# A three-layer graph network with a sequence block and experts: the router in one pass, the last expert sum in one operation, and moved pieces

## The diff under test

The router's weights are split into a part rounded to fp32r and the rest, side by side in a new tile of 16 columns; the router's matmul takes tokens and weights as fp32r and writes 16 columns for each tile, and VectorE adds the two halves before it takes the maximum. ScalarE makes the high part ahead of the first group, VectorE the low part at step 8. The last tile's sum over the experts is one reduce into d_tok in place of three halvings. In all tables steps are changed; the two of the expert stage are shown.

```diff
 THIRD_TAIL = dict(
-    probs_1=0, copy_p1=1, values=2, divide=2, turn_y=4, copy_y=4, project=6, add_attention=7, rsqrt_3=7, residual=9,
-    scale_twice=12, turn_tokens=14, tokens_high=14, tokens_low=15, router=17, logits=17, first=24, second=28,
-    router_exp=45, gates=48)
+    probs_1=0, copy_p1=2, values=1, divide=0, turn_y=2, copy_y=3, project=7, add_attention=6, rsqrt_3=2, residual=5,
+    scale_twice=9, turn_tokens=13, tokens_high=14, tokens_low=14, router=18, logits=16, first=21, second=26,
+    router_exp=45, gates=51)
 
 
 LAST = dict(
-    last_layer=1, h_tokens=1, rsqrt_0=1, h_residual=2, x_rsqrt_0=2, normalise_0=4, x_norm_0=4, turn_0=6, scale_0=6,
-    mixer_in=7, copy_xc=7, convolve=7, silu_z=8, silu_xc=9, skip=9, turn_xc=10, copy_tok=10, running_sums=11, gate_y=11,
-    mixer_out=13, add_mixer=13, square_1=13, rsqrt_1=13, add_x=14, normalise_1=17, turn_1=19, scale_1=19, fc1_a=20,
-    fc1_b=21, gelu_a=21, gelu_b=21, fc2=25, add_mlp=24, square_2=24, rsqrt_2=24, x_rsqrt_2=25, normalise_2=28,
-    x_norm_2=28, turn_2=31, scale_2=31, qk_0=32, qk_1=32, rotate_0=32, rotate_1=33, fold=35, keys_a=35, keys_b=35,
-    make_values=36, copy_values=36, scores_0=38, scores_1=39, mask_0=39, mask_1=40, shift_0=41, shift_1=42, exp_0=45,
-    exp_1=45, probs_0=48, probs_1=48, copy_p0=48, copy_p1=48, values=50, divide=50, turn_y=52, copy_y=52, project=53,
-    add_attention=53, rsqrt_3=53, residual=54, scale_twice=56, turn_tokens=58, tokens_high=58, tokens_low=59,
-    router=61, logits=61, first=67, router_exp=67, second=69, gates=71)
+    last_layer=1, h_tokens=1, rsqrt_0=1, h_residual=1, x_rsqrt_0=1, normalise_0=4, x_norm_0=1, turn_0=6, scale_0=4,
+    mixer_in=7, copy_xc=6, convolve=6, silu_z=7, silu_xc=9, skip=11, turn_xc=10, copy_tok=11, running_sums=11,
+    gate_y=10, mixer_out=13, add_mixer=12, square_1=13, rsqrt_1=12, add_x=19, normalise_1=15, turn_1=19, scale_1=19,
+    fc1_a=20, fc1_b=21, gelu_a=21, gelu_b=21, fc2=23, add_mlp=24, square_2=24, rsqrt_2=24, x_rsqrt_2=28,
+    normalise_2=29, x_norm_2=29, turn_2=31, scale_2=31, qk_0=32, qk_1=32, rotate_0=29, rotate_1=31, fold=34,
+    keys_a=33, keys_b=36, make_values=35, copy_values=36, scores_0=39, scores_1=42, mask_0=39, mask_1=42,
+    shift_0=42, shift_1=43, exp_0=45, exp_1=45, probs_0=48, probs_1=48, copy_p0=46, copy_p1=48, values=50,
+    divide=48, turn_y=51, copy_y=51, project=53, add_attention=53, rsqrt_3=46, residual=55, scale_twice=56,
+    turn_tokens=58, tokens_high=58, tokens_low=58, router=62, logits=61, first=61, router_exp=65, second=69,
+    gates=72)
...
@@ -331,6 +331,7 @@
         w1_l = sb("w1_l", [P, NHID], F32R)
         w3_l = sb("w3_l", [P, NHID], F32R)
 
+        router_w = sb("router_w", [P, 2 * NE], F32R)
         r_a = sb("r_a", [P, TILES])
         r_b = sb("r_b", [P, TILES])
         r_c = sb("r_c", [P, TILES])
@@ -390,6 +391,7 @@
         f_ready, h_read, squared, scaled = lanes("f_ready"), lanes("h_read"), lanes("squared"), lanes("scaled")
         x_ready, x_added, skipped = lanes("x_ready"), lanes("x_added"), lanes("skipped")
         resid_ready = sem("resid_ready")
+        router_high, router_low = sem("router_high"), sem("router_low")
         e_summed, silu_ready, hh_ready, eo_summed, eo_gated, out_ready, stored = (
             sem("e_summed"), sem("silu_ready"), sem("hh_ready"),
             sem("eo_summed"), sem("eo_gated"), sem("out_ready"), sem("stored"))
@@ -749,10 +751,12 @@
 
             def router(g):
                 pe.wait_ge(f_ready[g % LANES], g // LANES + 1)
+                if g == 0:
+                    pe.wait_ge(router_low, 1)
                 for k in range(GT):
                     j = g * GT + k
-                    mm = pe.matmul(ps[:, bank_of(g), k * NE:(k + 1) * NE], f_r[:, j * P:(j + 1) * P].bitcast(F32),
-                                   w("router"), start=True, stop=True)
+                    mm = pe.matmul(ps[:, bank_of(g), k * 2 * NE:(k + 1) * 2 * NE], f_r[:, j * P:(j + 1) * P],
+                                   router_w[:], start=True, stop=True)
                 mm.then_inc(lg_summed[g % LANES], 1)
 
             def bank_read(g, name):
@@ -1071,6 +1075,7 @@
                     act.wait_ge(tail_loaded, 16)
                     act.wait_ge(pad_zero, 1)
                     act.wait_ge(vb_ones, 2)
+                    act.activation(router_w[:, 0:NE], w("router"), ACT.Copy).then_inc(router_high, 1)
                 if at["scale_0"] == s:
                     norm_scale(0, g, w("ln1_w"), w("ln1_b"))
                 if at["copy_xc"] == s:
@@ -1573,10 +1578,11 @@
             def router_logits(g):
 
                 l, largest = own(lg, g), r_a[:, tiles_of(g)]
-                logits = ps[:, bank_of(g), 0:GT * NE].rearrange("p (j e) -> p j e", e=NE)
+                parts = ps[:, bank_of(g), 0:GT * 2 * NE].rearrange("p (j a e) -> p j e a", a=2, e=NE)
                 dve.wait_ge(lg_summed[g % LANES], g // LANES + 1)
-                link(dve.tensor_reduce(largest, logits, AX.X, ALU.max))
-                dve.tensor_tensor(l, logits, bcast(largest, NE), ALU.subtract).then_inc(lg_ready[g % LANES], 1)
+                link(dve.tensor_reduce(l, parts, AX.X, ALU.add))
+                link(dve.tensor_reduce(largest, l, AX.X, ALU.max))
+                dve.tensor_tensor(l, l, bcast(largest, NE), ALU.subtract).then_inc(lg_ready[g % LANES], 1)
 
             def router_first(g):
 
@@ -1672,6 +1678,10 @@
                 if s == 1:
                     link(dve.tensor_tensor(bc[:], w("ssm_b"), w("ssm_c"), ALU.mult))
                     link(dve.tensor_reduce(bcs[:], bc[:], AX.X, ALU.add))
+                if s == 8:
+                    dve.wait_ge(router_high, 1)
+                    dve.tensor_tensor(router_w[:, NE:], w("router"), router_w[:, 0:NE].bitcast(F32),
+                                      ALU.subtract).then_inc(router_low, 1)
                 if s + 2 < REST:
                     for k in range(NG):
                         pieces(k, s + 2)
@@ -1703,13 +1713,10 @@
                     weigh(c, 1)
                 for k in range(NG if j >= LAG else 0):
                     pieces(k, REST + j - LAG)
-            half = NE * C // 2
-            while half >= C:
-                dve.wait_ge(eo_gated, TILES)
-                link(dve.tensor_tensor(eo[:, 1, 0:half], eo[:, 1, 0:half], eo[:, 1, half:2 * half], ALU.add))
-                half //= 2
+            dve.wait_ge(eo_gated, TILES)
+            link(dve.tensor_reduce(d_tok[:, TILES - 1, :], eo[:, 1, :].rearrange("p (e c) -> p c e", e=NE), AX.X, ALU.add))
             dve.wait_ge(resid_ready, NG)
-            dve.tensor_tensor(y_tok[:, TILES - 1, :], eo[:, 1, 0:C], h_tok[:, TILES - 1, :], ALU.add).then_inc(last_ready, 1)
+            dve.tensor_tensor(y_tok[:, TILES - 1, :], d_tok[:, TILES - 1, :], h_tok[:, TILES - 1, :], ALU.add).then_inc(last_ready, 1)
```

More of the change, by code:

```diff
@@ L107 @@
     running_sums=17, gate_y=18, mixer_out=19, add_mixer=20, square_1=21, rsqrt_1=21, add_x=22, normalise_1=23,
[L108 to L111, removed]
@@ L112 @@
-    copy_p1=49, values=50, divide=51, turn_y=52, copy_y=53, project=53, add_attention=54, rsqrt_3=54,
-    residual=55, scale_twice=57, turn_tokens=58, tokens_high=59, tokens_low=59, router=60, logits=61,
-    router_exp=62, first=61, second=63, gates=65)
-SECOND_GROUP = dict(
[L118 to L127, removed]
@@ L130 @@
-THIRD_GROUP = dict(
[L131 to L138, removed]
+    turn_1=24, scale_1=25, fc1_a=25, gelu_a=26, fc1_b=27, gelu_b=28, fc2=29, add_mlp=30, square_2=31, rsqrt_2=31,
@@ new lines @@
+    x_rsqrt_2=32, normalise_2=33, x_norm_2=33, turn_2=34, scale_2=35, qk_0=35, rotate_0=36, qk_1=37, rotate_1=38,
+    fold=39, keys_a=40, keys_b=40, make_values=41, copy_values=42, scores_0=42, mask_0=43, scores_1=44, shift_0=44,
+    mask_1=45, exp_0=45, probs_0=46, shift_1=46, copy_p0=47, exp_1=47, probs_1=48, copy_p1=49, values=50, divide=51,
+    turn_y=52, copy_y=53, project=53, add_attention=54, rsqrt_3=54, residual=55, scale_twice=57, turn_tokens=58,
+    tokens_high=59, tokens_low=59, router=60, logits=61, router_exp=62, first=61, second=63, gates=65)
@@ new lines @@
+SECOND_GROUP = dict(
+    last_layer=49, h_tokens=49, rsqrt_0=48, h_residual=49, x_rsqrt_0=49, normalise_0=51, x_norm_0=56, turn_0=53,
+    scale_0=53, mixer_in=57, copy_xc=57, silu_z=58, convolve=57, silu_xc=60, skip=61, turn_xc=61, copy_tok=61,
+    running_sums=62, gate_y=62, mixer_out=65, add_mixer=68, square_1=69, rsqrt_1=69, add_x=70, normalise_1=70,
+    turn_1=71, scale_1=72, fc1_a=74, gelu_a=75, fc1_b=77, gelu_b=77, fc2=78, add_mlp=78, square_2=78, rsqrt_2=79,
+    x_rsqrt_2=86, normalise_2=81, x_norm_2=89, turn_2=84, scale_2=85, qk_0=85, rotate_0=85, qk_1=87, rotate_1=87,
+    fold=89, keys_a=90, keys_b=91, make_values=93, copy_values=93, scores_0=95, mask_0=95, scores_1=97, shift_0=97,
+    mask_1=97, exp_0=98, probs_0=100, shift_1=100, copy_p0=102, exp_1=102, probs_1=103, copy_p1=104, values=105,
```

(12 more changed lines are left out.)

## What the kernel has to compute

```python
flat = _rmsnorm(x, ln2_w).reshape(-1, Cx)                    # 2048 x 64
probs = jax.nn.softmax(flat @ router_w.T, axis=-1)           # 8 experts
tp, ti = jax.lax.top_k(probs, TOPK)                          # TOPK = 2
tp = tp / (jnp.sum(tp, axis=-1, keepdims=True) + 1e-09)
weights = jnp.sum(tp[..., None] * jax.nn.one_hot(ti, NE, dtype=flat.dtype), axis=1)
out = jnp.zeros_like(flat)
for e in range(NE):
    hh = jax.nn.silu(flat @ w1[e].T) * (flat @ w3[e].T)
    out = out + weights[:, e:e + 1] * (hh @ w2[e].T)
return x + out.reshape(Bx, Tx, Cx)
```

## The kernel as it stood

| what | value |
|---|---|
| time, median of 3 runs | 844.36 us (843.96 to 844.51) |
| the profiled execution, its own time | 844.2 us |
| its span, first to last instruction | 842.4 us |
| granted TensorE clock, mean | 0.998 |
| TensorE busy | 827.7 us (98%) |
| VectorE busy | 654.2 us (78%) |
| ScalarE busy | 565.8 us (67%) |
| GpSimd busy | 477.6 us (57%) |
| chain that ended last | PE 87%, DVE 7%, ACT 3% |

### One profiled run, no edit

How to read it: one execution, slowest core, us unless ns; L and a number is a source line. 1 busy time by engine, 2 the same in 40 slices (tenths; PEclk the granted TensorE clock), 3 DMA queues, 4 the chain that set the end, 5 groups by cost and what they waited for, 6 DMA issues and landing times.

```text
span 842.4 us, 17522 instructions
## 1 busy us (share of the span) xinstructions
PE 827.7 (98%) x6732; PEld 784.2 (93%) x6732; DVE 654.2 (78%) x1123; ACT 565.8 (67%) x941; POOL 477.6 (57%) x723
## 2 busy tenths in 40 slices
PE   8999999999999999999999999999999999999997
PEld 8999999999999999999999999889999998899897
DVE  6777777877889778788889778688876978876566
ACT  2676776786786866776786676667766677645643
POOL 2556565567857566457655748556566754464233
PEclk9999999999999999999999999999999999999999
DMA  5101100100100101001010010010100100000000
GB/s 190 60 2 23 23 6 17 23 10 16 24 4 21 21 4 25 12 12 25 1 24 18 7 23 13 13 19 5 24 12 14 23 1 14 2 4 4 8 4 10
DMA packets 25285, 16.00 MB, mean 19 GB/s; under 512 B 22387, under 2 KB 24037, under 8 KB 24960
## 3 DMA queue, kind: packets, MB, share of 16 engines
q1 hardware_dynamic: 24974, 14.90, 7.4%
q10 hardware_dynamic: 242, 0.16, 0.1%
HBM read 11.68 MB, written 3.38 MB: 18 GB/s over the span
## 4 chain that ended last, share of the span: by engine, by line
PE 87%; DVE 7%; ACT 3%; issue 1%; DMA 1%; SPq 0%; DVEq 0%
PE ps L506 40%; PE ps L492 9%; PE ps L515 8%; PE ps L516 7%; PE ps L517 7%; PE ps L884 4%; PE ps L869 2%; PE ps L870 1%; PE ps L481 1%; DVE buf_r L1377 1%; PE ps L661 1%; PE ps L700 1%; PE ps L640 1%; PE ps L648 1%; DVE buf L1692 1%
## 5 line engine op out<-in xcount | busy, mean ns | idle before, releaser
L1151 POOL TENSOR_TENSOR buf<-buf,mean_a 128x300 f32<-128x300 f32 x510 | 382.5, 778 | 278.7 <-ACT buf L933 274.0
L506 PE MATMUL ps<-gcn_sb,buf 113*128 113x150 f32 x2736 | 388.9, 294 | 1.2 <-DVE buf_r L1377 1.0
L506 PEld LDWEIGHTS ps<-gcn_sb,buf 113*128 113x128 f32 x2736 | 358.9, 189 | 2.1 <-DVE buf_r L1377 1.6
L923 ACT ACTIVATE buf_r<-ps 128x450 fp32r<-128x450 f32 x342 | 185.5, 547 | 107.3 <-PE ps L506 107.3
L1377 DVE TENSOR_TENSOR buf_r<-ps,buf_r 128x450 fp32r<-128x450 f32 x342 | 209.2, 623 | 56.0 <-ACT buf_r L923 54.8
L933 ACT ACTIVATE buf<-ps,c,bn_t 128x900 f32<-128x900 f32 x171 | 188.3, 1101 | 87.7 <-PE ps L517 86.6
L1402 DVE TENSOR_REDUCE buf<-buf 128x12 f32<-128x900 f32 (+1 forms) x171 | 184.6, 1079 | 1.1 <-POOL buf L1151 0.9
L1382 DVE TENSOR_SCALAR buf<-ps 113x512 f32<-113x512 f32 x171 | 117.8, 689 | 84.4 <-PE ps L492 82.9
L515 PE MATMUL ps<-buf_r,w1g_h 128*128 128x450 f32 x342 | 144.0, 421 | 0.3 <-ACT buf L933 0.2
L517 PE MATMUL ps<-buf_r,w1g_l 128*128 128x450 f32 x342 | 125.7, 367 | 0.0
L516 PE MATMUL ps<-buf_r,w1g_h 128*128 128x450 f32 x342 | 125.6, 367 | 0.0
(11 more groups left out here) (181 smaller groups left out, 636.9 us busy)
## 6 DMA issues: line engine op xcount, KB each, us to landing
buf_g<-gx_rows SPq DMA_DIRECT2D x43, 63.3 KB
gx_rows<-gx_parts SPq DMA_DIRECT2D x21, 126.6 KB, 3.7
moe_sb<-moe SPq DMA_DIRECT2D x1, 2064.0 KB, 13.2
x_tile<-x SPq DMA_DIRECT2D x21, 84.4 KB, 3.6
buf_g<-gx_rows SPq DMA_DIRECT2D x42, 42.2 KB
tail_sb<-tail SPq DMA_DIRECT2D x1, 1397.5 KB, 8.5
buf_g<-gx_rows SPq DMA_DIRECT2D x43, 21.1 KB
gcn_sb<-gcn SPq DMA_DIRECT2D x1, 574.0 KB, 4.1
```

The costliest lines, as they stand in the source:

```text
L506: mm = pe.matmul(g_ps[:, v, at:at + 2 * V], h1[:, par, b, :], g("mix", BR)[:, b % 2 * 2 * V:(b % 2 + 1) * 2 * V], start=(k == 0), stop=(k ...
L923: act.activation(gh[:, par, v * HALF:(v + 1) * HALF], g_ps[:, v, :], ACT.Copy).then_inc(g_high, 1)
L1151: a = pool.tensor_tensor(split(h2w[:, par, :], SF)[:, cols, :], split(h2[:, par, :], SF)[:, cols, :], mean_a[:].rearrange("p (a v) -> p a ...
```

## Forecast, written ahead of the run

TensorE was taken to bound the kernel, with only 4.2 us idle from 700 to 800 us. Router 1.6, end 0.4 and moved pieces 0.6 sum to 2.6 us: 844.4 - 2.6 = 841.8 us, range 839.4 to 844.2 us.

## On the chip

New time over old: 1.0031, so close to no change.

The changed kernel takes 847.32 us (median of 9 runs, 846.24 to 847.43) against 844.36 us before (843.96 to 844.51): 1.0031 times the time, with a 95% interval of 1.0021 to 1.0041. The profiled execution took 847.32 us, with a span of 845.3 us. The nine runs lie at two levels, four at 846.24 to 846.49 us and five at 847.32 to 847.43 us; the lower level has a mean granted clock of 0.999 to 1.000 in its records, the upper one 0.998.

A forecast was written before the change was run, and what follows sets the result against it.

The forecast's parts named there:

- the last term: Pieces moved in the tables: change the order in which engines meet their waits, gaining 0.6 of TensorE's 4.2 idle us.
- The way to the other side: In-order engine meets a moved piece before its input, holding back loop work; idle time doubles, 846.6 us; slower given 0.11.
- The router's term: Router matmuls on TensorE: fp32r leaves 16 records instead of 32, about 1.9 us less, of which 1.6 us counted.
- The end's term: Last sum on VectorE: one reduce replaces three halvings, saving VectorE 0.65 us; GpSimd's store then later, so 0.4 us gained.

## Looking back

### Why the prediction was wrong

It forecast 841.8 us (839.4 to 844.2) and gave 0.11 to slower; 847.32 us were measured, against 844.36 us before.

**The main cause.** Moved pieces let VectorE, which issues in order, meet operations whose inputs another engine had not finished, and what TensorE needed stood behind them. The new order also put operations of VectorE beside work of GpSimd that slowed them. The kernel before with nothing but the new tables took 848.47 us, 4.4 us more (3.6 us in its one run at full granted clock); the new code with the old tables took 842.44 us, 1.65 us less. On the new code, the loop's moves cost 2.0 us and those of the expert stage 1.7 us. Within them, 1.66 us came back when the end of the second group (projection to router) went back to its steps, and one single entry, the scaling of the third group's tokens three blocks earlier, cost 1.15 us alone (0.96 us against the kernel before on its own chip). Which of the expert stage's other moves make the remaining 0.6 to 0.8 us was not isolated, nor were the 13 steps of the second group's end tried one by one; that their cost begins with the scaling one step behind its inverse root is read from the trace, by VectorE's wait of 1.52 us there. Behind it three operations took 1.4 us longer than before, with GpSimd at work beside them; both went when that group's end went back, so how the cost is shared between the wait and the slowing is open.

**The step that failed** is the last term: the moved pieces were counted at a gain of 0.6 us, as "only part of the 4.2 idle us" that TensorE had from 700 to 800 us. That sets a bound on what they can win there and none on what they can lose. With the new code in both, the new tables made the kernel 4.9 us slower by the medians, and 3.8 to 4.05 us in the runs at the higher clock. The full diff held what was needed: in the second group the inverse root went from step 110 to 111 and its use from 115 to 112, and the low tokens, router and logits went from 117, 118 and 119 into one step. The root took GpSimd 2.4 us, and with the loop work ahead of it it ended 4.15 us after the row sums that it needs; VectorE, one step further, stood at the scaling 2.66 us after them.

**The way to the other side** that it named, a moved piece that is met before its input and holds back the loop, was the right mechanism and deserved far more than 0.11. Its 846.6 us came nearer than the forecast, but by luck: it let the idle time from 700 to 800 us double, and that time went from 4.2 to 4.3 us only. The largest loss lay from 650 to 680 us, where TensorE had 0.2 us of idle time before and 3.1 us after, and some came from a lower clock that was in no term.

**The router's term was nearly right.** It forecast 1.9 us less TensorE time, of which 1.6 us would reach the total. TensorE's router time fell by 1.6 us in all, from 3.9 to 2.3 us, with 16 records in place of 32. How much of this reached the total was measured only together with the end: 1.65 us for both, so about 1.3 us for the router if the whole gain of the end arrived. The added reduce on VectorE (0.22 us in each group) is within this.

**The end's term was near, with one wrong size.** 0.4 us were forecast, 0.3 us came. Before, GpSimd's add ended 0.34 us ahead of VectorE's, so the forecast's own rows gave 0.3 us and not 0.4 us. One reduce of 512 elements was taken at 0.69 us from a reduce whose elements lie side by side; this one reads with a stride of 64 elements and sums runs of 8, and takes 1.02 us. So VectorE's add, and not GpSimd's, still ends last, by 0.08 us, and its store is issued last.

**The clock adds 1 us to some runs.** With both changes of the code in, the loop's moves cost 2.0 us and those of the expert stage 1.7 us; added to 842.44 us they give 846.2 us, the lower level of the changed kernel (846.24 to 846.49 us). The upper one, five of nine runs, is 1 us higher. In the profiled execution TensorE stood idle for 1.36 us before 751.8 us, and from about 753 us on it ran at half clock for about 3.4 us. By stretches of 2 us:

```profile
750.00:752.00 2.00, 0.64 (x6) 0.47 (x4) 2.00 (x4) 1.09 (x4) 0.13 (x1) 1.00 0.00 0
752.00:754.00 2.00, 1.90 (x13) 1.76 (x13) 0.87 (x3) 0.00 (x0) 1.64 (x2) 0.78 0.00 0
754.00:756.00 2.00, 2.00 (x12) 2.00 (x11) 1.31 (x3) 0.00 (x0) 1.35 (x3) 0.50 0.03 8
756.00:758.00 2.00, 2.00 (x17) 2.00 (x17) 1.21 (x4) 0.87 (x2) 0.00 (x0) 0.87 0.17 33
```

The third number from the right is the granted clock: 1.00, 0.78, 0.50 and 0.87, so TensorE ran at 1.2 in place of 2.4 GHz for all of the third stretch and parts of its neighbours. The profiled executions of the old code with the new tables, and of the change with only the expert stage's tables new, show the same: idle for 1.35 and 1.36 us, then two stretches of 2 us at 0.60 and 0.54, and three at 0.79, 0.50 and 0.86. That the idle time brings this on is likely but not shown: the kernel in which only the third group's scaling had moved had the same 1.36 us of idle time, and its profiled execution kept 1.00 there. The mean granted clock of a run does not say it either. In the kernel before it is 0.998 as well, but there the clock falls only when TensorE has done its work:

```profile
832.00:838.00 6.00, 6.00 (x54) 5.99 (x52) 2.56 (x6) 1.53 (x4) 2.19 (x4) 1.00 0.05 11
838.00:842.00 4.00, 0.13 (x2) 0.00 (x0) 2.19 (x5) 0.00 (x0) 1.88 (x4) 0.70 0.08 16
```

### What to carry to other kernels

When a table or schedule moves pieces of engines that issue in order, list for every hand-over the distance between the producer's and the consumer's place, before and after, and hold it against the time that the producer needs in the trace, with the work that its engine still has to do ahead of it. Count from the last input of the producer and not from its table entry: in the expert stage the root's entry stands seven blocks ahead of the scaling in the new tables, but the row sums that it needs are made three blocks ahead, and VectorE waited 0.5 us. A distance that shrinks to a step or to nothing can cost what stands behind the consumer, even where that engine is only 78% busy, as VectorE was here. Whether it does is decided by what the bounding engine finds behind it: one wait of VectorE of 2.4 us for a product left TensorE no idle time in the 12 us behind it, and moving back the end of a group in which VectorE had waited 1.5 us gave 1.66 us. The idle time of the bounding engine bounds the gain of such moves, not their loss.

### What the runs showed of the hardware

- VectorE and GpSimd slow each other. The scaling of the tokens (128x512 elements, both inputs in SBUF) took 0.68 us in three of four groups before, and 1.19 to 1.24 us wherever GpSimd had begun an operation with two inputs 0.08 to 0.09 us ahead of it. Two of GpSimd's products (128x300) took 1.95 us beside the scaling in the loop, and 1.49 us before. In the changed kernel's loop a subtraction of 96x225 elements took 0.90 us and the cast behind it 0.73 us, against 0.38 and 0.27 us before. The Trainium skill, "SBUF — State Buffer", section "Who interferes with whom", says that a VectorE instruction with two inputs in SBUF contends with a GpSimd instruction that reads SBUF, and a cast in a two-port mode too; the trace agrees, with the numbers above, though no trace shows the mode in which the cast ran.
- A reduce of 512 elements per partition into 64 sums of 8, read with a stride of 64 elements, took 1.02 us; one of 512 adjacent elements into 8 sums took 0.69 us. Whether the stride or the short runs cost the 0.33 us was not tried.
- fp32r matmuls of only 16 columns leave one record and one weight load of 0.19 us each; 16 of them took 2.3 us of TensorE's busy time, 0.14 us each, against 0.24 us for the plain f32 form with 8 columns.
